# Four pairs of chunk 0's layer 1 ahead of chunk 1's layer 0, and three of five pieces of x0 sent behind the gathers

**Profile.** How to read it: one execution, slowest core, us unless ns; L and a number is a source line. 1 busy time by engine, 2 the same in 40 slices (tenths; PEclk the granted TensorE clock), 3 DMA queues, 4 the chain that set the end, 5 groups by cost and what they waited for, 6 DMA issues and landing times.

```text
span 120.1 us, 1123 instructions; the slowest of 8 cores (116.4 to 120.1 us)
## 1 busy us (share of the span) xinstructions
PE 99.4 (83%) x374; PEld 66.5 (55%) x374; DVE 79.5 (66%) x84; ACT 63.7 (53%) x84; POOL 78.1 (65%) x49
## 2 busy tenths in 40 slices
PE   0019549997394659999999999999999999999992
PEld 0013139985132658454756766657676867775740
DVE  1000085994490475999368989999899899991401
ACT  4001823839944490015999598878979639200200
POOL 1887880389720899998429986897789999800000
PEclk9999995899999999998888899999999999999959
DMA  3698037159995421999970000000000000000000
GB/s 33 223 307 264 10 54 302 28 102 209 228 233 128 131 63 64 206 233 250 201 271 3 0 0 5 0 0 0 0 0 0 0 0 0 0 5 0 0 0 0
DMA packets 4821, 10.67 MB, mean 89 GB/s; under 512 B 1482, under 2 KB 2475, under 8 KB 4668
## 3 DMA queue, kind: packets, MB, share of 16 engines
q1 hardware_dynamic: 4176, 10.45, 32.7%
q0 software_dynamic: 640, 0.16, 2.0%
HBM read 10.44 MB, written 0.16 MB: 88 GB/s over the span
## 4 chain that ended last, share of the span: by engine, by line
PE 67%; POOL 14%; DMA 8%; issue 5%; ACT 3%; DVE 1%; DVEq 0%
PE psum L707 23%; PE psum L697 19%; POOL gat L366 13%; PE psum L715 12%; DMA gat<-table_dram,index 7%; PE psum L670 4%; PE psum L677 4%; PE psum L789 3%; PE psum L720 2%; DMA ids_sb<-ids_dram 1%; DVE logit L607 1%; ACT high L433 1%; ACT left_rows L418 1%; ACT left L460 1%; ACT left L425 0%
## 5 line engine op out<-in xcount | busy, mean ns | idle before, releaser
L374 POOL TENSOR_TENSOR low<-prod,high 128x1024 fp32r<-128x1024 f32 x21 | 49.8, 2394 | 8.8 <-ACT high L433 8.8
L590 DVE TENSOR_TENSOR prod<-spread,psum 128x1024 f32<-128x1024 f32 x31 | 36.6, 1212 | 3.1 <-ACT psum L470 3.1
L697 PE MATMUL psum<-prod,w_sb 128*128 128x512 f32 x60 | 29.7, 615 | 2.5 <-issue 2.4
L366 POOL DMA_INDIRECT gat<-table_dram,index x20 | 21.3, 1063 | 9.9 <-issue 4.9
L707 PE MATMUL psum<-high,high_w_L 128*128 128x512 f32 x58 | 24.4, 420 | 2.6 <-ACT high L433 2.6
L433 ACT ACTIVATE high<-prod 128x1024 fp32r<-128x1024 f32 x21 | 21.9, 1054 | 3.3 <-DVE prod L590 3.0
L707 PE MATMUL psum<-high,low_w_L 128*128 128x512 f32 x58 | 23.3, 402 | 0.0
L715 PE MATMUL psum<-low,high_w_L 128*128 128x512 f32 x58 | 23.3, 484 | 0.0
L697 PEld LDWEIGHTS psum<-prod,w_sb 128*128 128x128 f32 x60 | 11.4, 193 | 12.7 <-issue 10.1
L707 PEld LDWEIGHTS psum<-high,high_w_L 128*128 128x128 f32 x58 | 11.2, 194 | 7.5 <-ACT high L433 2.6
L715 PEld LDWEIGHTS psum<-low,high_w_L 128*128 128x128 f32 x58 | 11.2, 195 | 7.2 <-issue 5.6
(11 more groups left out here) (46 smaller groups left out, 79.7 us busy)
## 6 DMA issues: line engine op xcount, KB each, us to landing
spread<-x_rows SPq DMA_DIRECT2D x40, 128.0 KB, 4.5
spread<-w_split_dram SPq DMA_DIRECT2D x1, 1024.0 KB, 5.1
spread<-w_split_dram SPq DMA_DIRECT2D x1, 896.0 KB
w_sb<-w_dram SPq DMA_DIRECT2D x2, 384.0 KB
w_sb<-w0a_dram SPq DMA_DIRECT2D x1, 512.0 KB, 5.2
spread<-w0b_dram SPq DMA_DIRECT2D x1, 512.0 KB, 6.3
left_rows<-wt_dram SPq DMA_DIRECT2D x1, 512.0 KB
right_rows<-wt_dram SPq DMA_DIRECT2D x1, 512.0 KB
```

What stands on the lines that cost most here:

```text
L366: pool.indirect_dma_start(out=gat[0:rows, c, j, :], out_offset=None, in_=table, in_offset=bass.IndirectOffsetOnAxis(ap=index[0:rows, c, j: ...
L374: pool.tensor_tensor(low[:, h, :, :], prod[:, RING_AT[item] % RING, :, :], high[:, h, :, :].bitcast(F32), ALU.subtract).then_inc(pool_low, 1)
L590: dve.tensor_tensor(to, spread[:, c, g, :].unsqueeze(1).to_broadcast([P, 2, N]), x[c][:, :, :], ALU.mult).then_inc(prod_done, 1)
L697: last = pe.matmul(z[c], w_sb[kind][:, at + t, :], prod[:, RING_AT[item] % RING, t, :], start=starts and t == 0, stop=ends and t == 1)
```

**Old kernel.**

| | us |
|---|---|
| median of 3 runs | 123.08 (122.26 to 124.32) |
| the profiled execution | 122.46 |
| its span on the slowest core (core 3) | 120.1 |
| PE busy | 99.4 (83%) |
| VectorE (DVE) busy | 79.5 (66%) |
| GpSimd (POOL) busy | 78.1 (65%) |
| ScalarE (ACT) busy | 63.7 (53%) |
| spans of the eight cores | 116.4 to 120.1 |

**Reference program.**

```python
e = jnp.stack([tbl_f[ids[:, f]] for f in range(39)], axis=1)      # (512, 39, 16)
x0 = xk = e
direct = []
for idx, (W, b) in enumerate([(w0, b0), (w1, b1), (w2, b2)]):     # W: (39, fields of xk, 128)
    z = relu(jnp.einsum('bhd,bkd,hks->bsd', x0, xk, W) + b[None, :, None])
    if idx != 2:
        xk = z[:, :64, :]
        direct.append(z[:, 64:, :])
    else:
        direct.append(z)
z = jnp.sum(jnp.concatenate(direct, axis=1), axis=-1)             # (512, 256)
h = jnp.concatenate([z, dense_ctx], axis=1)
h = jnp.maximum(h @ W_top1 + b_top1, 0.0)
h = jnp.maximum(h @ W_top2 + b_top2, 0.0)
return h @ W_top3
```

**Patch.** Chunk 1's layer 0 follows four pairs of chunk 0's layer 1 (0, 1, 2 and the whole pair 3), no longer six; pairs 4 to 9 come behind it, all split, with two by VectorE. The right transposes of chunk 1 stand behind pair 3, no longer behind pair 4. The first sums of low parts come one pair behind, no longer four. Of the five pieces of x0 the first two are sent as before and three only when chunk 1's gathers are in. GpSimd takes the low part of layer 2's weights behind the low part of pair 2, no longer ahead of it. The seven outputs of chunk 1's layer 0 stand behind pairs 5, 6 and 7, no longer behind pairs 8 and 9.

```diff
+EARLY_PIECES = 2
-FIRST_LOW_BEHIND = 4
+FIRST_LOW_BEHIND = 1
@@
-    (0, "L1"): ((0, None), (1, None), (2, "pool"), (4, "pool"), (5, "pool"), (6, "pool"),
-                (7, "tile"), (8, "pool"), (3, None), (9, "pool")),
+    (0, "L1"): ((0, None), (1, None), (2, "pool"), (3, None), (4, "pool"), (5, "tile"), (6, "pool"),
+                (7, "pool"), (8, "tile"), (9, "pool")),
@@
-CUT = 6
+CUT = 4
@@
-RIGHT_AFTER = (0, "L1", 4)
+LOW_WEIGHTS_AFTER = (0, "L1", 2)
+RIGHT_AFTER = (0, "L1", 3)
@@
-OUTPUTS_AFTER = {(0, "L1", 8): ((1, "L0"), (0, 1, 2, 3, 4, 5)), (0, "L1", 9): ((1, "L0"), (6,))}
+OUTPUTS_AFTER = {(0, "L1", 5): ((1, "L0"), (0, 1, 2)), (0, "L1", 6): ((1, "L0"), (3, 4)),
+                 (0, "L1", 7): ((1, "L0"), (5, 6))}
@@ sync
-            for p in range(len(PIECES)):
+            for p in range(EARLY_PIECES):
                 load_spread(0, p)
             for n, (at, end) in enumerate(GROUPS):
                 sp.wait_ge(gathered[1][n], 16 * (end - at))
+            for p in range(EARLY_PIECES, len(PIECES)):
+                load_spread(0, p)
@@ gpsimd
-            pool.wait_ge(high_w_ready, 2)
-            pool.tensor_tensor(low_w["L2"] ..., ALU.subtract).then_inc(low_w_ready, 1)
             for item in ITEMS:
                 if way(item) == "pool":
                     take_low(item)
+                if item == LOW_WEIGHTS_AFTER:
+                    pool.wait_ge(high_w_ready, 2)
+                    pool.tensor_tensor(low_w["L2"] ..., ALU.subtract).then_inc(low_w_ready, 1)
```

More of the change, by code:

```diff
@@ L398, in _ @@
             pool.tensor_copy(shifted("right"), shifts_of(1)).then_inc(right_rows_ready, 1)
-            pool.wait_ge(high_w_ready, 2)
-            pool.tensor_tensor(low_w["L2"][:, :, :].rearrange("p t s -> p (t s)"), to_split["L2"],
-                               high_w["L2"][:, :, :].rearrange("p t s -> p (t s)").bitcast(F32),
-                               ALU.subtract).then_inc(low_w_ready, 1)
             for item in ITEMS:
@@ L407, in _ @@
                     take_low(item)
+                if item == LOW_WEIGHTS_AFTER:
+                    pool.wait_ge(high_w_ready, 2)
+                    pool.tensor_tensor(low_w["L2"][:, :, :].rearrange("p t s -> p (t s)"), to_split["L2"],
+                                       high_w["L2"][:, :, :].rearrange("p t s -> p (t s)").bitcast(F32),
+                                       ALU.subtract).then_inc(low_w_ready, 1)
         @block.scalar
```

**Effect.** Slower: a run takes 1.7% more time than it did.

The kernel after takes 124.9 us (median of 4 runs, 124.69 to 124.96) against 122.81 us for the kernel before on the same chip: a ratio of 1.0167, 95% interval 1.0124 to 1.021. It is slower by about 2.1 us, clear of the noise; whether by more than 2% stays open. In some executions the cores of one die show a lower granted clock and the time is some per cent longer: ratios and intervals leave these out, medians and ranges keep them. The forecast was 122.5 us, with a range up to 124.3. The profiled execution took 124.69 us, its slowest core (core 7) 122.6 us, and the eight cores 118.2 to 122.6 us.

A forecast was written before the change was run, and what follows sets the result against it. TensorE was taken to set the end: 3.2 us won before the right transposes' end, shrunk to 0.3 by ScalarE's high parts and outputs and VectorE's product, plus a little for DMA queues, giving 122.5 us, 8 in 10 between 120.2 and 124.3.

The forecast's parts named there:

- the gathers: Chunk 1's gathers of x0: with three pieces sent later, in near 36 us, so the right transposes end near 43.1, against 46.33.
- ScalarE's row: Behind chunk 1's layer 0: six high parts at 1.04 and seven outputs at 0.67, 10.9 us, last high part ready at 61.2.
- the 3.2 us won at the right transposes: Chunk 1's right transposes end near 43.1 us against 46.33; most of this gain was expected to be lost again.
- VectorE's next product: Chunk 1's next product waits on VectorE for pair 8's low part; its own high part begins near 62.6, against 62.93.
- the DMA queues: Lower load on the DMA queues was to add a little gain to the 0.3 us; no separate size given.
- The 0.3 us: TensorE waits behind ScalarE's high parts and VectorE's product, and leaves there only 0.3 us earlier than before.
- The rival for a slower end: Gathers still land near 39, layer 0's products end near 52, ScalarE's 10.9 us follow: about 125 us; no separate chance given.

**Why the prediction was wrong.**

- **What happened.** The kernel after took 124.9 us against 122.8. The change took TensorE's idle time from one place and made as much in another. Before, 4.0 us of idle lay between 36 and 44 us, at the gathers and copies of chunk 1. After, on a core that did not wait for x0, TensorE waits 1.90 + 0.75 + 0.76 + 0.52 = 3.9 us for high parts between 52 and 62 us, behind a row of six high parts and seven outputs on ScalarE. From chunk 1's left transposes to the last output of layer 2 the new order alone, with all five pieces of x0 sent early as before, took 73.4 us on six of the eight cores, against 71.0 before, with the same work on TensorE. That ScalarE's row sets this end is shown: with chunk 1's pieces issued earlier, 0.69 us taken out of the row brought the end 0.8 us forward, and 0.58 us put in set it 0.5 us back. What each moved pair or output adds to the 2.4 us, no run separates.
- **And on top, late pieces.** VectorE's first product of chunk 1's layer 1 needs all pieces of chunk 1's x0, and they come later. That costs 0.9 us on the mean core and 2.9 on core 7, the slowest of the profiled execution. With layer 2's whole weights and four small loads issued behind these pieces the wait vanished on all eight cores (73.3 us on each, against 73.3 to 76.2). On core 7 half of the 2.9 us is the wait: chunk 1's first high part began 33.63 us after the first product of chunk 0's layer 1, not 32.15. The other 1.4 us arise behind it, and there TensorE, after a pause of 1.99 us, had a granted clock of 0.50 from 67 to 70 us: a matmul that took 0.39 us took 0.63.

```profile
65.83 0.47 PE L712 MATMUL psum<-high,high_w_L 128*128 128x512 f32 x1 [1.99 <-ACT high L438]
68.70 0.63 PE L712 MATMUL psum<-high,high_w_L 128*128 128x512 f32 x1
```

- **The sum.** On the mean core: 1.8 us won because the left transposes start 7.1 us after the first product of chunk 0's layer 1 and no longer 8.9; 2.3 lost to the order, 0.9 to the pieces; 1.4 us in all. The measured 2.1 us are those of the slowest core; in the profiled execution that is a core that waited for the pieces. With both costs cut (the loads moved behind the pieces, one output out of the row) the kernel took 122.7 us, level with the one before.
- **Right: the gathers.** They were to be in near 36 us and the right transposes to end near 43.1. Measured on a core that began 0.5 us later: 35.7 and 43.4 us.
- **Right: ScalarE's row.** The forecast took the row for the new limit, its last high part ready at 61.2 us, and expected the 3.2 us won at the right transposes to shrink to 0.3. Measured: 61.8 us, again on that later core. On a core that waited for no piece, chunk 1's first high part began 32.15 us after the first product; the forecast gave 62.6 − 30.5 = 32.1, the trace before 32.46.
- **Wrong: VectorE's next product, and the DMA queues.** The step that failed: the forecast let chunk 1's first product of layer 1 wait for pair 8's low part alone. It put the wait for chunk 1's x0 at nothing, and even counted a little gain for a lower load on the DMA queues. The load was not lower, it was later. The twelve transfers of the three late pieces now stand on SyncE between the gathers and chunk 1's store. On core 7 SyncE issued them from 35.8 to 42.7 us and five more loads to 45.0; the store left at 45.1 us, and the first piece, which waits for it, at 48.9. The last piece landed at 63.16, where VectorE could have begun at 62.0. Counted from the first product of chunk 0's layer 1, store and first piece left 2.2 us later than on the slowest core before. In place of nothing, the wait cost 0.9 us on the mean core and 2.9 on the slowest. Before, it was not the store that held the first piece: on all eight cores it left 0.1 us after GpSimd's low part of layer 2's weights.
- **The store behind its forerunners.** Chunk 0's store, on core 0 issued 4.4 us behind the load ahead of it, let the first piece go after 2.5 us. Chunk 1's took 4.4 us on the mean core after, and 3.2 (2.5 to 4.1) with the other loads moved behind it. The Trainium skill (DMA: Bandwidth & Descriptors, section on queues, rings and completion order) says that on each DMA engine the descriptors of one ring are consumed in order. The longer waits agree with that, but no run here tells it from transfers that share the same DMA engines.
- **Wrong: one core stood for eight.** The 0.3 us were reckoned against the slowest core before. Against that core they came (80.28 us from the first product to the last output without the wait, 80.53 before). But the mean core before took 79.9 us, so the order with the early gathers, even free of any wait for x0, was 0.4 us slower, not faster. That makes two mis-sized terms, and both fell on the slower side.
- **The rival for a slower end** (gathers still late, about 125 us) came near the time for another reason: the gathers were early.

**What to carry to other kernels.**

Idle time that is closed on the critical engine is won only if what feeds that engine afterwards has room: add up the busy time of the feeding engine over the stretch in which it has to deliver, here 11.2 us of ScalarE for the high parts of six pairs and seven outputs. When transfers are put off, follow the queue they are put off into to its next user; here the next chunk's store and its pieces left 2.2 us later on the slowest core. And where cores differ, measure from a common event within a core: the time of the slowest core hid differences of 0.5 us which such a span showed to 0.05.

**What else the runs showed.**

TensorE's granted clock fell to half after a pause near chunk 0's first pairs, on some cores and not on others. With layer 2's weights and the small loads issued behind chunk 1's pieces, core 1 had paused 3.49 us (28.65 to 32.14) before its first whole pair. Its stretches (us, busy time of PE, PEld, DVE, ACT, POOL, then the granted clock):

```profile
31.00:33.00 2.00, 0.86 (x2) 0.30 (x2) 0.69 (x1) 1.90 (x5) 1.06 (x2) 1.00 0.08 5
33.00:35.00 2.00, 1.45 (x3) 0.56 (x3) 1.93 (x3) 1.92 (x4) 1.14 (x2) 0.52 0.22 46
35.00:37.00 2.00, 2.00 (x4) 0.90 (x3) 2.00 (x2) 0.95 (x1) 0.96 (x1) 0.50 0.69 232
37.00:39.00 2.00, 2.00 (x4) 0.67 (x2) 0.15 (x1) 0.77 (x3) 1.81 (x1) 0.50 0.44 121
39.00:41.00 2.00, 2.00 (x11) 1.65 (x10) 0.00 (x0) 0.00 (x0) 2.00 (x2) 0.77 0.99 279
```

At 0.50 (1.2 GHz) six matmuls of the first whole pairs took 5.49 us, where core 7 of the kernel after took 3.11 at 1.00 (2.4 GHz). Its left transposes began 9.10 us after the first product of chunk 0's layer 1, not 6.95, and this core ended last (121.2 us). A fall near 58 us, inside ScalarE's row, cost nothing: in that kernel the time from the left transposes to the last output was 73.3 us with it and without it. Before the change a granted clock of 0.87 between 31 and 44 us (cores 0, 4 and 7) did not show: their left transposes began 8.7 to 9.1 us after that product, those of the other cores 8.6 to 9.2, as TensorE waited for the gathers anyway. With that wait closed, it does.

The issue of a transfer on SyncE was not of fixed length either: 0.42 us as a rule, but 1.91 us for one of the twelve late pieces on core 7, and 2.46 at most on core 0. Why, no run here tells.
